# Two transformer layers on one core: a new order of side work, one angle table for layer 1, and a second queue for key rows

**Profile.** How to read it: one execution, slowest core, us unless ns; L and a number is a source line. 1 busy time by engine, 2 the same in 40 slices (tenths; PEclk the granted TensorE clock), 3 DMA queues, 4 the chain that set the end, 5 groups by cost and what they waited for, 6 DMA issues and landing times. The chain is left out here.

```text
span 1161.9 us, 21715 instructions
## 1 busy us (share of the span) xinstructions
PE 975.2 (84%) x8805; PEld 360.6 (31%) x8805; DVE 744.8 (64%) x893; ACT 691.4 (60%) x1331; POOL 348.1 (30%) x542
## 2 busy tenths in 40 slices
PE   2249558967898899889999988999999899999784
PEld 1113123412234223242223334334332332333342
DVE  9136437646665768957888857885899668762111
ACT  2014215637465578565888845775788658779551
POOL 5845762397352401224001132312111100110411
PEclk9567678867798979899999988998999889999888
DMA  4240221000040400002000100400000000000000
GB/s 107 50 55 17 40 32 25 2 1 1 1 56 2 55 1 2 2 1 29 2 2 2 27 4 2 56 2 10 1 2 2 2 10 2 1 3 2 1 10 10
DMA packets 22027, 18.25 MB, mean 16 GB/s; under 512 B 2664, under 2 KB 21800, under 8 KB 21928
## 3 DMA queue, kind: packets, MB, share of 16 engines
q1 hardware_dynamic: 21112, 16.79, 9.3%
q10 hardware_dynamic: 816, 0.08, 0.1%
HBM read 2.76 MB, written 1.05 MB: 3 GB/s over the span
## 5 line engine op out<-in xcount | busy, mean ns | idle before, releaser
L907 ACT ACTIVATE probs<-ps 128x512 f32<-128x512 f32 (+2 forms) x1152 | 587.1, 573 | 273.9 <-PE ps L570 261.6
L778 DVE TENSOR_REDUCE max_parts<-ps 128x2 f32<-128x1024 f32 (+1 forms) x512 | 582.2, 1183 | 129.0 <-PE ps L551 65.6
L596 PE MATMUL ps<-probs,v_cols 128*32 128x256 f32 (+1 forms) x4864 | 375.4, 387 | 49.6 <-POOL probs L1074 42.9
L547 PE MATMUL ps<-k_rows,q_rows 48*128 48x512 bf16 (+3 forms) x832 | 170.3, 380 | 42.0 <-DMA q_rows<-qs_terms 30.4
L1074 POOL TENSOR_SCALAR_AFFINE_SELECT probs<-probs 128x512 f32<-128x512 f32 x128 | 81.3, 640 | 395.6 <-ACT probs L907 395.3
L570 PE MATMUL ps<-q_rows,k_rows 50*128 50x512 bf16 (+3 forms) x832 | 169.4, 374 | 26.8 <-issue 10.2
L596 PEld LDWEIGHTS ps<-probs,v_cols 128*32 128x32 f32 x4864 | 102.2, 111 | 218.6 <-issue 148.5
L771 DVE TENSOR_REDUCE max_parts<-ps 128x4 f32<-128x512 f32 x64 | 61.1, 955 | 100.2 <-PE ps L551 99.8
L570 PE MATMUL ps<-q_rows,k_rows_early 50*128 50x512 bf16 (+1 forms) x448 | 95.3, 369 | 7.8 <-ACT probs L907 6.0
L570 PEld LDWEIGHTS ps<-q_rows,k_rows 50*128 50x128 bf16 x832 | 44.4, 94 | 178.4 <-ACT probs L907 121.6
L547 PE MATMUL ps<-k_rows_early,q_rows 48*128 48x512 bf16 (+2 forms) x448 | 89.7, 367 | 5.2 <-DVE max_parts L778 2.9
(11 more groups left out here) (150 smaller groups left out, 715.2 us busy)
## 6 DMA issues: line engine op xcount, KB each, us to landing
q_rows<-qs_terms SPq DMA_DIRECT2D x96, 64.0 KB
k_rows<-ks_terms SPq DMA_DIRECT2D x72, 64.0 KB
k_rows_early<-ks_terms SPq DMA_DIRECT2D x24, 64.0 KB
x_res<-in_L_attn_x SPq DMA_DIRECT2D x4, 256.0 KB, 6.0
q_rows<-neg_max_rows SPq DMA_DIRECT2D x64, 4.0 KB
out_x<-x_res SPq DMA_DIRECT2D x4, 256.0 KB, 2.3
w_t<-in_L_ffn_w SPq DMA_DIRECT2D x2, 256.0 KB, 6.6
w_qkv_raw<-in_L_attn_w_qkv SPq DMA_DIRECT2D x1, 192.0 KB, 4.2
```

The lines of the kernel that those rows point to most:

```text
L547: last = pe.matmul(PS[:, bank + e, at:at + w], Q[rows, b, 2 * g + pair, P * q:P * (q + 1)], k[rows, 2 * g + pair, 0:w], start=True, stop=( ...
L596: last = pe.matmul(PS[32 * j:32 * (j + 1), O_BANK, q0 + lo:q0 + hi], VX[:, l, kt, v:v + 32], PR[:, s, at + lo:at + hi], start=(kt == 0 and ...
L778: dve.tensor_reduce(MX[:, c, q, 2 * pair:2 * pair + 2], PS[:, 2 * (use % 2):2 * (use % 2) + 2, 0:w], AX.X, ALU.max).then_inc(m_read, 1)
L907: act.activation(PR[:, slot + i, 0:w_all], PS[:, E_BANK0 + use % E_BANKS, 0:w_all], ACT.Exp, scale=SCALE)\
```

**Starting point.**

| | us |
|---|---|
| median of 3 runs | 1165.52 (1156.34 to 1171.76) |
| the profiled execution's own time | 1163.72 |
| its span in the trace | 1161.9 |
| TensorE matmuls busy | 975.2 (84%) |
| VectorE busy | 744.8 (64%) |
| ScalarE busy | 691.4 (60%) |
| GpSimd busy | 348.1 (30%) |

**Reference program.**

```python
def _layernorm(x, axis=-1, eps=1e-05):
    m = jnp.mean(x, axis=axis, keepdims=True)
    v = jnp.var(x, axis=axis, keepdims=True)
    return (x - m) / jnp.sqrt(v + eps)
...
        q = _rotate(q, cos, sin)
        k = _rotate(k, cos, sin)
        scores = jnp.einsum('bhqd,bhkd->bhqk', q, k) / math.sqrt(D_HEAD)
        causal = jnp.tril(jnp.ones((n, n), dtype=bool))
        scores = jnp.where(causal[None, None], scores, -jnp.inf)
        attn = jax.nn.softmax(scores, axis=-1)
        out = jnp.einsum('bhqk,bhkd->bhqd', attn, v)
        out = out.transpose(0, 2, 1, 3).reshape(b, n, d)
        return out @ w_o
...
        bw1 = _binarize(w1)          # mean(|w|) * sign(w), by rows
        h = jax.nn.gelu(jnp.einsum('bsd,hd->bsh', x, bw1) + b1, approximate=False)
        out = jnp.einsum('bsh,dh->bsd', h, _binarize(w2)) + b2
...
        h = jax.nn.silu(gate) * up   # gate, up: x by int8-valued weights / 127
        return jnp.einsum('bsh,dh->bsd', h, wd)
    x = L0_attn_x
    x = x + _L0_attn_ref(_layernorm(x, axis=-1), L0_attn_w_qkv, L0_attn_w_o, L0_attn_log_scale)
    x = x + _L0_ffn_ref(_layernorm(x, axis=-1), L0_ffn_w1, L0_ffn_b1, L0_ffn_w2, L0_ffn_b2)
    x = x + _L1_attn_ref(_layernorm(x, axis=-1), L1_attn_W_q, L1_attn_W_k, L1_attn_W_v, L1_attn_W_o)
    x = x + _L1_ffn_ref(_layernorm(x, axis=-1), L1_ffn_w_gate, L1_ffn_w_up, L1_ffn_w_down)
```

**Patch.** Positions that hold a query, key or output projection get no maxima step. Where a position has an exponential step, the maxima step whose width comes nearest to the width that the exponential step leaves of 512 columns is taken from the same unit. The exponentials follow a unit's last maxima step by six positions instead of five, and the turn of the maxima by two instead of one. Some side jobs run between the two halves of a position, for all engines; the down projection is done in two halves, the statistics have positions of their own.

Layer 1's angles are computed once, in a table with one row for each frequency and block, and spread to all partitions by two matmuls for each block. The key rows of blocks 0 and 1 of layer 0 go out on ScalarE's queue, their terms made by VectorE and ScalarE; the loads of the other rows are spread over positions; the weights are loaded later. Angles are computed in three parts, the signs of the weights on ScalarE; the norm multiplies and adds instead of subtracting and multiplying.

```diff
-LEAD = 5
+LEAD = 6
 LAG = 2
+TURN = 2
 PRSTEPS = 3
-GATES = 1
+GATES = 2
...
+BY_ACT = {("ks", 0, 0), ("ks", 0, 1)}
 FIXED = {
-    -1: [("stats", 0, 0), ("angle", 0, 0), ("norm", 0, 0, 0), ("sin", 0, 0), ("xt", 0, 0, 0), ("angle", 0, 1),
-         ("cos", 0, 0), ("q", 0, 0), ("k", 0, 0), ("qs", 0, 0), ("ks", 0, 0), ("v", 0, 0), ("kload", 0, 0),
-         ("qload", 0, 0), ("sin", 0, 1), ("cos", 0, 1), ("stats", 0, 1), ("norm", 0, 1, 0), ("angle", 0, 2),
-         ("angle", 0, 3)],
-    0: [("xt", 0, 1, 0)],
-    1: [("q", 0, 1), ("qs", 0, 1), ("qload", 0, 1)],
-    3: [("k", 0, 1), ("ks", 0, 1), ("kload", 0, 1)],
-    4: [("v", 0, 1), ("sin", 0, 2), ("sin", 0, 3)],
-    5: [("cos", 0, 2), ("cos", 0, 3)],
-    9: [("stats", 0, 2), ("norm", 0, 2, 0)],
+    -1: [("stats", 0, 0, 0), ("angle", 0, 0), ("angle", 0, 2, 0), ("norm", 0, 0, 0), ("sin", 0, 0), ("xt", 0, 0, 0),
+         ("cos", 0, 0), ("stats", 0, 1, 0), ("angle", 0, 1), ("sin", 0, 1), ("q", 0, 0), ("k", 0, 0), ("qs", 0, 0),
+         ("ks", 0, 0), ("kload", 0, 0, 0, 1, 2), ("v", 0, 0), ("qload", 0, 0, 0, 1, 2), ("norm", 0, 1, 0), ("xt", 0, 1, 0), ("masks",),
+         ("cos", 0, 1), ("table",), ("stats", 0, 2, 0), ("stats", 0, 3, 0), ("angle", 0, 2, 1)],
+    0: [("q", 0, 1), ("angle", 0, 2, 2), ("qs", 0, 1)],
+    1: [("k", 0, 1), ("ks", 0, 1), ("kload", 0, 1, 0, 1, 2), ("wload",), ("angle", 0, 3, 0)],
+    2: [("v", 0, 1), ("angle", 0, 3, 1)],
+    3: [("angle", 0, 3, 2)],
+    4: [("sin", 0, 2), ("sin", 0, 3), ("angle", 1, 0, 0)],
+    5: [("angle", 1, 0, 1)],
+    6: [("angle", 1, 0, 2)],
+    7: [("sin", 1, 0)],
+    8: [("cos", 0, 2), ("norm", 0, 2, 0)],
+    11: [("cos", 0, 3)],
     12: [("xt", 0, 2, 0)],
-    13: [("q", 0, 2), ("qs", 0, 2), ("qload", 0, 2)],
-    15: [("k", 0, 2), ("ks", 0, 2), ("kload", 0, 2)],
-    16: [("v", 0, 2)],
-    17: [("stats", 0, 3), ("norm", 0, 3, 0)],
-    18: [("wprep",)],
-    20: [("xt", 0, 3, 0)],
-    21: [("q", 0, 3), ("qs", 0, 3), ("qload", 0, 3), ("turn", 0), ("turn", 1)],
-    23: [("k", 0, 3), ("ks", 0, 3), ("kload", 0, 3)],
-    24: [("v", 0, 3)],
-    25: [("turn", 2), ("turn", 3)],
-    26: [("turn", 4), ("turn", 5)],
-    40: [("angle", 1, 0)],
-    43: [("angle", 1, 1)],
-    46: [("angle", 1, 2)],
-    49: [("angle", 1, 3)],
-    53: [("sin", 1, 0)],
-    55: [("cos", 1, 0), ("cos", 1, 1)],
-    57: [("cos", 1, 2), ("cos", 1, 3)],
+    14: [("q", 0, 2), ("qs", 0, 2)],
+    16: [("k", 0, 2), ("ks", 0, 2)],
+    17: [("v", 0, 2)],
+    18: [("cos", 1, 0)],
+    19: [("turn", 0)],
+    20: [("sign",), ("bin", 0)],
+    22: [("bin", 1)],
+    23: [("deq",)],
+    24: [("norm", 0, 3, 0)],
+    25: [("turn", 1)],
+    27: [("turn", 2)],
+    28: [("xt", 0, 3, 0)],
+    30: [("q", 0, 3), ("qs", 0, 3)],
+    32: [("k", 0, 3), ("ks", 0, 3)],
+    33: [("v", 0, 3)],
+    36: [("turn", 3)],
+    38: [("turn", 4)],
+    40: [("turn", 5)],
 }
-E_REST = {54}
-FIRST_PREP1, FIRST_FFN = 60, 28
-
-E_JOBS = {"xt": 1, "v": 1, "at": 1, "maxt": 1, "turn": 1}
+FIRST_SPREAD, FIRST_FFN = 42, 34
+E_REST = set()
+
+M_REST = {"q", "k", "proj"}
...
+EARLY = {"out", "q", "k", "proj", "down", "at", "xt", "v", "maxt", "turn", "spread", "up"}
+
+E_JOBS = {"xt": 1, "v": 1, "at": 1, "maxt": 1, "turn": 1, "spread": 2, "up": 1}
 M_JOBS = {"q": 1, "k": 1, "out": 1, "proj": 1, "down": 1}
...
+    def move_rows(p, kind, l, b):
+        for at, term in ((p + 1, 0), (p + 2, 1), (p + 2, 2)):
+            side[at].append((kind, l, b, term))
+
     for p, jobs in FIXED.items():
         side[p] += jobs
+        for job in jobs:
+            if job[0] in ("q", "k") and p >= 0 and (job[0] + "s",) + job[1:] not in BY_ACT:
+                move_rows(p, job[0] + "load", *job[1:])
     m_at, e_at, pv_at, rest = {}, {}, {}, set(E_REST)
+    m_rest = {p for p, jobs in FIXED.items() if p >= 0 and any(job[0] in M_REST for job in jobs)}
     m_end, e_end = {}, {}
-    free = 26
...
+    def put(p, *jobs):
+
+        while p in heavy:
+            p += 1
+        heavy.add(p)
+        if any(job[0] in M_REST for job in jobs):
+            m_rest.add(p)
+        side[p] += jobs
+        return p
...
         if ei < last and p not in rest:
             n, t = STEPS[ei]
             if n in m_end and p >= m_end[n] + LEAD:
                 e_at[p] = STEPS[ei]
-                pv_at[p + LAG] = STEPS[ei]
-                ei += 1
-                if t == TPB * (UNITS[n][1] + 1) - 1:
-                    l, b, g = UNITS[n]
-                    side[p + LAG].append(("keep", n))
-                    side[p + LAG + 1].append(("out", n))
-                    if g == NG - 1:
-                        e_end[l, b] = p
-                        side[p + LAG + 2].append(("at", l, b))
-                        side[p + LAG + 3].append(("proj", l, b))
-                        waiting.append((p + LAG + 3, "ffn", l, b))
-                        if (l, b) == (0, 3) and late_k:
-                            side[p + 1].append(("kload", 1, 2))
+                width = BLK - exp_step(n, t)[1]
+        if todo_m and p not in m_rest:
+
+            n, left = todo_m[0]
+            t = min(left, key=lambda t: (abs(max_step(n, t)[2] - width), t))
+            left.remove(t)
+            m_at[p] = (n, t)
+            if not left:
+                todo_m.pop(0)
+                m_end[n] = p
+                side[p].append(("msplit", n))
+                side[p + TURN].append(("maxt", n))
...
+            if t == UNIT_END[n]:
+                l, b, g = UNITS[n]
+                side[p + LAG].append(("keep", n))
+                side[p + LAG + 1].append(("out", n))
+                if g == NG - 1:
+                    e_end[l, b] = p
+                    q = put(p + LAG + 2, ("at", l, b))
+                    q = put(q + 1, ("proj", l, b))
+                    side[q + 1].append(("stats", l, b, 1))
+                    waiting.append((q + 1, "ffn", l, b))
+                    if (l, b) == (0, 3) and late_k:
+                        move_rows(p, "kload", 1, 2)
+        if p >= FIRST_SPREAD and spreads and p not in heavy:
+            put(p, ("spread", spreads.pop(0)))
...
+            side[p].append(("norm", l, b, int(what == "ffn")))
+            q = put(p + 3, ("xt", l, b, int(what == "ffn")))
             if what == "ffn":
-                side[p].append(("norm", l, b, 1))
-                side[p + 3].append(("xt", l, b, 1))
-                side[p + 4].append(("up", l, b, 0))
-                side[p + 5].append(("up", l, b, 1))
-                rest |= {p + 4, p + 5}
-                side[p + 7].append(("down", l, b))
+                q += 1
+                chunks = list(range(CHUNKS[l]))
+                for group in (chunks[:CHUNKS[l] // 2], chunks[CHUNKS[l] // 2:]):
+                    q = put(q, *[("up", l, b, c) for c in group])
+                    rest.add(q)
+                for half in range(2):
+                    q = put(q + 2 - half, ("down", l, b, half))
                 if l == 0:
-                    waiting.append((p + 8, "prep", 1, b))
-                free = p + 6
+                    side[q + 1].append(("stats", 1, b, 0))
+                    waiting.append((q + 1, "prep", 1, b))
             else:
-                side[p].append(("norm", l, b, 0))
-                side[p + 3].append(("xt", l, b, 0))
-                side[p + 4] += [("q", l, b), ("qs", l, b), ("qload", l, b)]
-                side[p + 6] += [("k", l, b), ("ks", l, b)]
+                q = put(q + 1, ("q", l, b), ("qs", l, b))
+                move_rows(q, "qload", l, b)
+                q = put(q + 2, ("k", l, b), ("ks", l, b))
                 if b != 2 or (0, 3) in e_end:
-                    side[p + 6].append(("kload", l, b))
+                    move_rows(q, "kload", l, b)
                 else:
                     late_k = True
-                side[p + 7].append(("v", l, b))
-                free = p + 8
+                q = put(q + 1, ("v", l, b))
+            free = q + 1
...
+def side_jobs(p, early):
+    return [job for job in SIDE[p] if (job[0] in EARLY and p >= 0) == early]
...
+BY_DVE = {("ks", 0, 0), ("ks", 0, 1)}
+TURNED_BY_DVE = {("angle", 0, 0), ("angle", 0, 1), ("cos", 0, 1)}
...
+        def load_rows(eng, kind, dst, which, term_of, done, parts=(0, 1, 2)):
+
+            no = TERM_NO[kind][(kind,) + which]
+            for term in parts:
+                eng.wait_ge(terms[kind], 3 * no + term + 1)
+                for n in range(PARTS):
+                    if term_of[n] == term:
+                        for e in range(2):
+                            at = HALF * e + DH * n
+                            eng.dma_start(dst[at:at + DH, :, :], SPL[kind][HALF * e:HALF * (e + 1), term, :])\
+                              .then_inc(done, 16)
...
             load_inputs()
+            write_ones()
             for p in POSITIONS:
                 for job in SIDE[p]:
                     if job[0] == "qload":
-                        l, b = job[1:]
-                        if l == 1:
```

(204 more changed lines are left out.)

510 lines of the change are left out of this document (247 added, 263 removed).

**Forecast.** TensorE was taken to bound the kernel from 360 to 1100 us, with idle waits before that. Sum: 1165.5 - 12 - 10 - 22 - 7 - 10 - 5 + 6 = about 1105 us, range 1068 to 1140 us.

**After the run.** The kernel now needs 7.5% less time.

| | before | after |
|---|---|---|
| median, us | 1164.02 | 1077.02 (1071.01 to 1080.38) |
| ratio | | 0.9247, 95% interval 0.917 to 0.9324 |
| span of the profiled execution, us | 1161.9 | 1078.6 |
| TensorE busy, us | 975.2 | 956.2 |
| TensorE idle (span less busy), us | 186.7 | 122.4 |

The kernel became 87 us faster. In the two traces 83.3 us are gone: 64.3 us of TensorE's idle time and 19.0 us of its busy time, although it has 16 more matmul records.

A forecast was written before the change was run, and what follows sets the result against it.

The forecast's parts named there:

- the order of steps: No term in the first 360 us; the change takes no matmul out of 360 to 1100 us, so only about 5 us there.
- the dense stretch: From 360 to 1100 us, TensorE busy 691 of 740 us at a clock of 0.95; only about 5 us less expected.
- GpSimd's long runs: In the first 360 us, angles, weight signs and norms delay masks and splits; cutting them wins 22 and 7 us.
- the waits for masks: In the first 360 us, products wait 32.8 us for masks made on GpSimd; 22 us less expected.
- those for the split maxima: In the first 360 us, turns of maxima wait 15.7 us for the split on GpSimd; 7 us less expected.
- The two queues: At the start, key rows on ScalarE's queue: 12 us less before the first maxima, 10 us less for row maxima.
- the step that overlaps key and query rows: Before the first maxima, a 30.4 us wait: both transfer sets overlap on two queues, weights load later; 12 us less.
- The wait ahead of the first scores: A 10.2 us wait for the first row maxima, queued behind block 1's key rows; 10 us less expected.
- The clock: Between 120 and 360 us, denser work should lift TensorE's clock, worth some 10 us.
- spreading matmuls: Eight matmuls added on TensorE to spread layer 1's angle table, expected to cost about 6 us.
- The strongest way to end slower: Exponentials wait for maxima in the long units: 35 us lost, 20 us won early, 1190 us; slower had chance 0.06.

**Why the prediction was right, and where a step of it failed.**

I predicted 1105 us, 1068 to 1140; the kernel took 1077.02 us. Direction and range were right; the gain of 87 us was larger than the 60 us forecast. The range was hit partly by luck: 22 us were put on the queues, where going back to one queue cost 13 us, and nothing on the order of steps in the sparse first 360 us, where most of the gain came; undoing the order cost 34 us.

**The main cause of the outcome** is that TensorE, which runs its program in order, stood less behind other engines: its idle time fell from 186.7 to 122.4 us, that is 64.3 of the 83.3 us by which the traces differ; the other 19.0 us are less busy time. A unit is one layer, block of rows and group of heads; there are 32, counted from 0. Of the 64.3 us, 59.4 went before the end of unit 9 (124.7 us idle until then before, 65.3 after). No single part carries it. Undoing the order of steps and side jobs cost 34 us (1111.41 us), the largest part isolated. Relieving GpSimd alone in the kernel before won 28 us (1137.23 us against 1165.51). Putting the key rows back on one queue cost 13 us (1089.99 us), a size that is uncertain, as its interval overlaps with that of the changed kernel. In TensorE's idle time up to unit 9 the three are 18.6, 27.0 and 5.4 us, 51.0 of the 59.4. These are measured from both ends, so they need not add up exactly.

**The order of steps was taken for worth nothing beyond 5 us; this step failed.** The prediction gave the order no term in the first 360 us, and about 5 us in the dense stretch behind them (TensorE busy 691 of 740 us), as the change takes no matmul out of it. For the middle, units 9 to 23, that held: they took 485.9 us instead of 490.5. But with the whole order undone, TensorE was idle 18.6 us longer by the end of unit 9. Undone one at a time, side jobs between the halves of a position were worth 20 us (1096.91 us) and matched widths 19 us (1096.17 us). With side jobs behind the steps the products waited 22.3 us for masks instead of 6.4, while waits for norms fell from 41.9 to 32.3 us; with unmatched widths TensorE waited for VectorE's maxima 46 times instead of 19. In the traces about half of either loss is idle time (7.5 of 14.5 us and 9.8 of 17.0 us); the rest is busy time, whose cause is not shown. The same sum of matmuls does not mean the same time: what stands ahead of a wait in an in-order program decides whether the wait is seen.

**GpSimd's long runs: the mechanism held, and the sizes of the waits were near.** Forecast were 22 us off the waits for masks and 7 us off those for the split maxima; in the first 360 us they fell by 30.3 us (32.8 to 2.5) and 8.0 us (15.7 to 7.7). With GpSimd's weight run and three of its four angle blocks left out of the kernel before, the waits for masks in that stretch fell to 5.7 us, but those for the split only to 13.2; the 28 us won are close to the 29 forecast. The mechanism is still at work in what is left: the 7.7 us are one wait, for the first maxima, which VectorE had ready at 57.8 us and GpSimd, busy with angles, split at 67.2 us.

**The two queues: the step that overlaps key and query rows failed, the other held in part.** I expected the first maxima 12 us earlier because the two sets of transfers would run beside each other. They started at 48.28 us instead of 50.65, and with one queue at 49.65: while the rows were loaded, two queues moved 66 GB/s at a DMA busy share of 0.52, and one moved 69 GB/s at 0.50. The Trainium skill says as much in "DMA: Bandwidth & Descriptors", section "Issuing engines are not separate DMA queues": DMAs started from different engines run on the same DMA engines and interleave, and only time to initiate them is saved. By that rule the trace agrees, on the rate. The same page, in "Why a DMA increments its semaphore by 16 and not by 1", says that a transfer is spread over the largest number of engines up to 16 that divides the slowest dimension of both sides; with 64 source and 8 destination partitions that is, as an estimate, 8 of 16, a share of 0.50. The trace is near it and not at it: from 30 to 42 us, with rows moving all the time, the share was 0.58, and no row shows single engines.

What the second queue did give is order: the row maxima no longer stood behind block 1's key rows. The wait ahead of the first scores fell from 10.2 to 2.2 us, near the 10 us forecast, but with one queue it was 4.9 us, so only part of it is the second queue's. With one queue the first scores came 6.6 us later (82.35 instead of 75.79 us); 3.8 us of this arose because block 0's query rows, now last in the queue, left their buffer later and so held up GpSimd. The first unit ended 6.1 us later. The rest of the 13 us is not traced to the queue: in the last eight units, which that edit does not touch, the trace lost another 5.9 us at a lower clock (0.94 instead of 0.97).

**The clock.** I had put 10 us on a higher clock between 120 and 360 us, and there it rose from 0.78 to 0.87. Up to the end of unit 9 TensorE was busy 286.2 us instead of 288.5, of which 12.2 us are the eight new spreading matmuls, so the work that both kernels have took some 14 us less. This is no firm size: between the ends of units 4 and 5 the trace of the changed kernel has a clock of 0.74 and 52.2 us, and the five variants of that kernel, each with one part or the whole order undone or the queue put back, took 39.9 to 45.1 us there at 0.89 to 1.00. The spreading matmuls lie in that stretch; they took twice the 6 us forecast there, and 7.9 to 9.7 us in the variants.

**The strongest way to end slower did not come true.** Positions without a maxima step were to starve the exponentials in the long units. (The 35 us lost and 20 us won that were put on it make about 1180 us and not the 1190 written.) From unit 9 to 23 TensorE was idle 28.8 us, against 26.6 before. With a maxima step in every position again the kernel took 1075.21 us, no difference in time: TensorE was idle 15.8 us longer and busy 18.3 us less, at a clock of 0.922 instead of 0.910.

**What stays open.** The last eight units take 16 us less than before (228.2 to 212.3 us): 5.8 us less idle and 10.1 us less busy, at a clock of 0.97 instead of 0.93. The busy part is in part the clock of this one trace, as the five variants of the changed kernel, with much the same work there, took 214.6 to 219.6 us at 0.94 to 0.96. The idle part is common to all six (12.6 to 13.9 us, against 19.1 before), and with GpSimd relieved in the kernel before nothing was gained (228.7 us, 19.1 idle), so neither that nor the order explains it. What is left there are the feed-forward parts (a second gate buffer, down projections in halves) and the longer leads; none of these was run alone.

**What to carry to other kernels.**

When engines run one shared plan in order, read first what stands just ahead of each wait: work moved to that place hides the wait, and it can be worth nearly as much as making the awaited engine faster (20 us against 28 us here). Check that the moved work does not wait itself: here waits for norms grew from 32.3 to 41.9 us. A second DMA queue gave a small urgent transfer a way around a long one here (its wait was 2.2 us with two queues and 4.9 with one); it did not make the long one faster (66 GB/s with two queues, 69 with one). Cut long runs of an engine that is mostly idle, if a bounding engine waits for short jobs of it.

**What the runs showed of the hardware that I had not expected.**

GpSimd's time for an operation of one shape depends strongly on its form. Groups of GpSimd by form in the kernel before (count, busy us, mean ns): line 408 multiplies and adds constants, line 409 only subtracts a constant; line 395 subtracts and multiplies.

```profile
L395 POOL TENSOR_SCALAR x_norm<-x_res,ln_mv,ln_tmp 128x128 f32<-128x128 f32 x60 | 47.2, 799 | 3.3 <-POOL ln_tmp L1053 3.0 <-PE ps L570 0.2
...
L409 POOL TENSOR_SCALAR cos_sin<-cos_sin 128x512 f32<-128x512 f32 x6 | 9.0, 1495 | 0.5
...
L408 POOL TENSOR_SCALAR cos_sin<-cos_sin 128x512 f32<-128x512 f32 x6 | 3.7, 621 | 0.5
```

The changed kernel writes both as multiply and add:

```profile
L446 POOL TENSOR_SCALAR x_norm<-x_res,ln_tmp 128x128 f32<-128x128 f32 x64 | 28.5, 459 | 1.8
...
L478 POOL TENSOR_SCALAR cos_sin<-cos_sin 128x512 f32<-128x512 f32 x2 | 1.3, 638 | 0.2
```

The subtraction of a constant took 1495 ns and 638 ns as a multiply and add; the norm 799 and 459 ns. On the norms that saved 19 us of GpSimd (47.2 to 28.5 us), of which 6.4 us went into two new small operations that prepare the factors.

TensorE's busy time is no fixed cost of a number of matmuls: the changed kernel was busy 956.2 us in its trace, the one with a maxima step in every position 937.9 us with as many matmuls (8821), at mean granted clocks of 0.91 and 0.922. Between the ends of units 4 and 5 the first had a clock of 0.74 and took 52.2 us, the second 0.92 and took 41.75 us. A difference of some 10 us in busy time between two single traces is therefore no safe sign of an effect. Idle time was steadier: in the last eight units it was 12.6 to 13.9 us in all six kernels with the change, while busy time went from 198.9 to 205.9 us.
